# Four-layer graph network: x first and in halves, constants moved off TensorE, and new orders of all engines

## What was changed

- x of graph 0 is loaded in two halves, the first of them ahead of all else, and rounded in halves. The edge factors come as full rows of 128 equal values (56 KB) and no longer as two columns of them. The edge product on TensorE stands behind the first adjacency products.
- The constant of the last relation is taken out of the maximum: it is subtracted from the other six relations' constants and added on GpSimd to the bias `rel_b`, so that the rank product of layer 0 has 768 columns and not 896.
- The bias of the GIN's second product is added to x2 on GpSimd; the matmul that brought it goes.
- The rows of the distance product lie in tiles of 128 partitions with zeros below, which GpSimd writes at the start; before, they had 36 partitions.
- The order of the steps is new on all engines; ScalarE's warm-up of its Exp table moves from the start to the third norm.

```diff

@@ -57,9 +57,12 @@
-ROW_AT, COL_AT, ONE_AT = 0, 64, 20
+ROW_AT, COL_AT, ONE_AT = 0, 64, 32
 BLOCKS = [0, 1, 3, 4, 2, 5, 6]
+
+
+NRANK = (NREL - 1) * C
@@ -79,6 +82,7 @@
 NB = BCOLS["gin2"][1]
+NROW = BCOLS["se"][1]
 NBIAS = NB + N
@@ -91,6 +95,7 @@
 AT_PARTS = ((range(0, 1), range(1, 2), range(2, 3), range(3, 4)), (range(0, HT), range(HT, T)))
+X_PARTS = ((range(0, HT), range(HT, T)), (range(0, T),))
 PARTS_BEFORE = (0, len(AT_PARTS[0]))
@@ -137,7 +142,7 @@
         bias_sb = sb("bias_sb", [P, NBIAS])
-        rel_b = bias_sb[:, NB:].rearrange("p (t c) -> p t c", t=T)
+        gin_b2, rel_b = bias_sb[:, NROW:NB], bias_sb[:, NB:].rearrange("p (t c) -> p t c", t=T)
         const_sb = sb("const_sb", [P, NCONST])
@@ -150,10 +155,11 @@
         gate_bias = sb("gate_bias", [P, 2])
-        rows_f = sb("rows_f", [P, NREL * C])
-        rows_hi = sb("rows_hi", [P, NREL * C], F16)
-        rank_rel = sb("rank_rel", [P, NREL * C], F16)
-        rank_b, bias_hi = sb("rank_b", [P, NB], F16), sb("bias_hi", [P, NB], F16)
+        rows_f = sb("rows_f", [P, NRANK])
+        rows_hi = sb("rows_hi", [P, NRANK], F16)
+        rank_rel = sb("rank_rel", [P, NRANK], F16)
+        last_const = sb("last_const", [P, C])
+        rank_b, bias_hi = sb("rank_b", [P, NROW], F16), sb("bias_hi", [P, NROW], F16)
         ones = sb("ones", [P, P], F16)
@@ -221,7 +227,8 @@
             b.feat_cols = own("feat_cols", [P, T, P], BF16)
-            b.left_rows, b.right_rows = own("left_rows", [KD, N], BF16), own("right_rows", [KD, N], BF16)
+            b.dist_rows = own("dist_rows", [P, 2, N], BF16)
+            b.left_rows, b.right_rows = b.dist_rows[:, 0], b.dist_rows[:, 1]
@@ -240,7 +247,7 @@
                               .rearrange("p (r c) -> p r c", r=NREL) for k in range(2))
-        edge_f_sb, edge_ones = sb("edge_f", [REL, NREL, 2]), sb("edge_ones", [REL, P])
+        edge_ones = sb("edge_ones", [REL, P])
@@ -350,14 +358,16 @@
-            def x_load(g):
-                sp.dma_start(graph[g].x_in, x[g].rearrange("(t p) c -> p t c", p=P)).then_inc(x_loaded[g], 16)
+            def x_load(g, part):
+                t = slice(X_PARTS[g][part][0], X_PARTS[g][part][-1] + 1)
+                sp.dma_start(graph[g].x_in[:, t], x[g].rearrange("(t p) c -> p t c", p=P)[:, t])\
+                    .then_inc(x_loaded[g][part], 16)
...
             def edges_load(k):
-                sp.dma_start(*((edge_w_sb, edges[0]), (edge_f_sb[:], edges[1][:, :, 0:2]))[k]).then_inc(s["edges_loaded"], 16)
+                sp.dma_start(*((edge_w_sb, edges[0]), (edge_sb, edges[1]))[k]).then_inc(s["edges_loaded"], 16)
@@ -373,10 +383,10 @@
                 rows = slice(ONE_AT, ONE_AT + 2)
-                sp.dma_start(bias_sb[rows, 0:NB], biases[rows, 0:NB]).then_inc(s["bias_rows_loaded"], 16)
+                sp.dma_start(bias_sb[rows, 0:NROW], biases[rows, 0:NROW]).then_inc(s["bias_rows_loaded"], 16)
             def rel_b_load():
-                sp.dma_start(bias_sb[:, NB:], biases[:, NB:]).then_inc(s["rel_b_loaded"], 16)
+                sp.dma_start(bias_sb[:, NROW:], biases[:, NROW:]).then_inc(s["rel_b_loaded"], 16)
@@ -458,6 +469,10 @@
+            def distance_zeros(g):
+
+                nc.gpsimd.memset(graph[g].dist_rows[:], 0.0).then_inc(s["memsets_done"], 1)
+
             def idents():
@@ -499,8 +514,28 @@
+            def gin_bias():
+                pool.wait_ge(s["rel_b_loaded"], 16)
+                step(p.tensor_scalar(gin_b2, gin_b2, SX, 1.0, ALU.mult, ALU.mult))
+
+            def x2_and_bias(g):
+
+                b = graph[g]
+                pool.wait_ge(s["x2_lo_done"], g + 1)
+                stepped()
+                p.tensor_tensor(b.x2, b.x2, gin_b2.unsqueeze(1).to_broadcast([P, T, C]), ALU.add)\
+                    .then_inc(s["x_bias_done"], 1)
+
+            def relation_bias():
+
+                pool.wait_ge(s["rel_b_loaded"], 16)
+                pool.wait_ge(s["rel_rows_done"], 3)
+                step(p.tensor_tensor(rel_b, rel_b, last_const[:].unsqueeze(1).to_broadcast([P, T, C]), ALU.add))
+                stepped()
+
             def x_and_bias(g):
-                pool.wait_ge(x_loaded[g], 16)
+                for loaded in x_loaded[g]:
+                    pool.wait_ge(loaded, 16)
                 pool.wait_ge(s["rel_b_loaded"], 16)
@@ -627,9 +663,10 @@
-            def x_hi(g):
-                act.wait_ge(x_loaded[g], 16)
-                hi_from(graph[g].x[0], graph[g].x_in, SX).then_inc(s["x_hi_done"], 1)
+            def x_hi(g, part):
+                t = slice(X_PARTS[g][part][0], X_PARTS[g][part][-1] + 1)
+                act.wait_ge(x_loaded[g][part], 16)
+                hi_from(graph[g].x[0][:, t], graph[g].x_in[:, t], SX).then_inc(s["x_hi_done"], 1)
@@ -646,19 +683,28 @@
                                         (slice(2 * C, 4 * C), first[:, 2 * C:], MASK_COL),
-                                        (slice(4 * C, NREL * C), second[:, 0:3 * C], MASK_ONE)):
+                                        (slice(4 * C, NRANK), second[:, 0:2 * C], MASK_ONE)):
                     ins = nc.scalar.activation(rows_f[:, cols], src, ACT.Copy, scale=mask_sb[:, mask:mask + 1])
...
+            def relation_last():
+
+                last, rows = graph[1].bank[3][:, 2 * C:3 * C], slice(ONE_AT, ONE_AT + 2)
+                act.wait_ge(s["edge_psum"], 2)
+                act.wait_ge(s["rel_rows_done"], 1)
+                hi_from(tiles(rows_f[rows, 0:4 * C]), last[rows].unsqueeze(1).to_broadcast([2, T, C]), -SW)\
+                    .then_inc(s["rel_rows_done"], 1)
+                hi_from(last_const[:], last, 1.0).then_inc(s["rel_rows_done"], 1)
+
             def bias_rows():
...
                 act.wait_ge(s["bias_rows_loaded"], 16)
-                hi_from(bias_sb[:, 0:NB], bias_sb[:, 0:NB], SW).then_inc(s["bias_scaled"], 1)
+                hi_from(bias_sb[:, 0:NROW], bias_sb[:, 0:NROW], SW).then_inc(s["bias_scaled"], 1)
...
                 act.wait_ge(s["shift_rows_done"], 1)
-                hi_from(bias_hi[:], bias_sb[:, 0:NB], 1.0).then_inc(s["bias_hi_done"], 1)
+                hi_from(bias_hi[:], bias_sb[:, 0:NROW], 1.0).then_inc(s["bias_hi_done"], 1)
@@ -786,7 +832,8 @@
                 act.wait_ge(s["featT_psum"], g + 1)
-                hi_from(graph[g].left_rows[:], graph[g].bank[3].bitcast(BF16)[0:KD, 0:N], 1.0)\
+                act.wait_ge(s["memsets_done"], MEMSETS + g + 1)
+                hi_from(graph[g].left_rows[0:KD], graph[g].bank[3].bitcast(BF16)[0:KD, 0:N], 1.0)\
                     .then_inc(s["left_done"], 1)
@@ -902,14 +951,17 @@
             def zero_biases():
-                v.memset(bias_sb[:, 0:NB], 0.0).then_inc(s["bias_zeroed"], 1)
+                v.memset(bias_sb[:, 0:NROW], 0.0).then_inc(s["bias_zeroed"], 1)
...
                 dve.wait_ge(s["edges_loaded"], 2 * 16)
-                v.tensor_tensor(edge_sb, edge_w_sb, edge_f_sb[:, :, 0:1].to_broadcast([REL, NREL, C]), ALU.mult)\
+                v.tensor_tensor(edge_sb, edge_w_sb, edge_sb, ALU.mult)\
                     .then_inc(s["edge_scaled"], 1)
+                dve.wait_ge(s["edge_scaled"], 2)
+                v.tensor_tensor(edge_sb[:, 4:6], edge_sb[:, 4:6], edge_sb[:, 6:7].to_broadcast([REL, 2, C]),
+                                ALU.subtract).then_inc(s["edge_scaled"], 1)
@@ -931,7 +983,7 @@
             def relation_rows_hi():
-                dve.wait_ge(s["rel_rows_done"], 1)
+                dve.wait_ge(s["rel_rows_done"], 2)
                 rows_at.append(step(v.tensor_copy(rows_hi[:], rows_f[:])))
@@ -948,7 +1000,7 @@
                 dve.wait_ge(s["bias_hi_done"], 1)
-                less_hi(rank_b[:], bias_hi[:], bias_sb[:, 0:NB]).then_inc(s["rank_done"], 1)
+                less_hi(rank_b[:], bias_hi[:], bias_sb[:, 0:NROW]).then_inc(s["rank_done"], 1)
@@ -970,12 +1022,12 @@
                 first = graph[0]
-                dve.wait_ge(s["x_hi_done"], 1)
+                dve.wait_ge(s["x_hi_done"], 2)
                 lo_from(first.x[1], first.x_in, first.x[0], SX).then_inc(x_lo_done[0], 1)
...
                 last = graph[GRAPHS - 1]
-                dve.wait_ge(s["x_hi_done"], GRAPHS)
+                dve.wait_ge(s["x_hi_done"], 3)
                 lo_from(last.x[1], last.x_in, last.x[0], SX).then_inc(x_lo_done[GRAPHS - 1], 1)
@@ -1158,6 +1210,7 @@
                 dve.wait_ge(s["gin_psum"], g + 1)
+                dve.wait_ge(s["x_bias_done"], GRAPHS + g + 1)
                 norm_at[g, 2] = step(v.scalar_tensor_tensor(out=b.y3, in0=tiles(b.bank[3]), scalar=DOWN,
@@ -1178,7 +1231,8 @@
                 dve.wait_ge(s["featT_psum"], g + 1)
-                v.tensor_copy(graph[g].right_rows[:], graph[g].bank[3].bitcast(BF16)[KD_RIGHT:KD_RIGHT + KD, 0:N])\
+                dve.wait_ge(s["memsets_done"], MEMSETS + g + 1)
+                v.tensor_copy(graph[g].right_rows[0:KD], graph[g].bank[3].bitcast(BF16)[KD_RIGHT:KD_RIGHT + KD, 0:N])\
                     .then_inc(s["right_done"], 1)
@@ -1393,10 +1450,10 @@
```

(70 more changed lines are left out.)

167 lines of the change are left out of this document (77 added, 90 removed).

## The computation

```python
def _L0_gnn_ref(features, A1, A2, W, W_edges, b):
    ...
    A_fwd = [A1, A2, shifted]
    A_list = A_fwd + [jnp.swapaxes(a, 1, 2) for a in A_fwd]
    A_list.append(eye)
    ...
    HW = jnp.einsum('bnf,rfo->rbno', features, W[:, :F]) + jnp.einsum('rd,rdo->ro', W_edges, W[:, F:])[:, None, None, :]
    AHW = jnp.einsum('rbnm,rbmo->rbno', A, HW)
    out = jnp.max(AHW, axis=0) + b
def _L1_gnn_ref(...):          # GCN: two adjacency layers with batch norms and a skip
    h = _bn(x, bn1_gamma, bn1_beta, bn1_mean, bn1_var)
    out = _lrelu(_gcn(h, adj, w1, b1))
    out = _bn(out, bn2_gamma, bn2_beta, bn2_mean, bn2_var)
    out = _lrelu(_gcn(out, adj, w2, b2))
    skip = _gcn(h, adj, w_skip, b_skip)
    return out + skip
def _L2_gnn_ref(x, adj, eps, W1, b1, W2, b2):      # GIN
    aggregated = jnp.einsum('bnm,bmd->bnd', adj, x)
    h = (1.0 + eps) * x + aggregated
    h = jax.nn.relu(h @ W1 + b1)
    return h @ W2 + b2
def _L3_gnn_ref(...):          # conv branch, message branch, GRU
    h = jax.nn.relu(_bn(_conv1d(xc, conv1_w, 0), ...))
    x_conv = jnp.transpose(jax.nn.relu(_bn(_conv1d(h, conv2_w, 8), ...) + xc), (0, 2, 1))
    s = x @ w_se.T + b_se
    sq = jnp.sum(s * s, axis=-1)
    dist = sq[:, :, None] + sq[:, None, :] - 2.0 * jnp.einsum('bnd,bmd->bnm', s, s)
    A = jnp.exp(-dist) * mask
    x_nmp = jnp.einsum('bnm,bmd->bnd', A, jax.nn.relu(x @ w_msg.T + b_msg))
    ...                        # GRU over [x_conv, x_nmp] and x
x = _layernorm(x + _L0_gnn_ref(x, adj, adj, ...), axis=-1)
x = _layernorm(x + _L1_gnn_ref(x, adj, ...), axis=-1)
x = _layernorm(x + _L2_gnn_ref(x, adj, ...), axis=-1)
x = _layernorm(x + _L3_gnn_ref(x, mask=adj, ...), axis=-1)
```

## Baseline

| what | value |
|---|---|
| time, median of 3 runs | 126.67 us (126.64 to 127.93) |
| span of the profiled execution, slowest core (its own trace) | 125.5 us |
| PE, TensorE matmul busy | 110.0 us (88%), 770 instructions |
| DVE, VectorE busy | 96.5 us (77%), 272 instructions |
| ACT, ScalarE busy | 77.8 us (62%), 175 instructions |
| POOL, GpSimd busy | 53.9 us (43%), 103 instructions |
| DMA, mean over the span | 60 GB/s, 7.50 MB |

### Profiler output for the unedited kernel

One profiled execution on the slowest core, in us unless ns is written; L12 is line 12 of the kernel. 1 busy time (PEld: TensorE's weight loads), 2 busy tenths in 40 slices (PEclk: granted clock), 3 DMA queues, 4 the chain that ended last, 5 costly groups with the idle time before them and its releaser, 6 DMA issues.

```text
span 125.5 us, 2315 instructions; the slowest of 8 cores (123.9 to 125.5 us)
## 1 busy us (share of the span) xinstructions
PE 110.0 (88%) x770; PEld 67.7 (54%) x770; DVE 96.5 (77%) x272; ACT 77.8 (62%) x175; POOL 53.9 (43%) x103
## 2 busy tenths in 40 slices
PE   6929999999999999999867789999999999999510
PEld 2305864565655545635543349885678555468300
DVE  1345799999999978797999984949644498579992
ACT  4038497972408458569586589078999564365452
POOL 8009880840141040552940007894799985000000
PEclk9985599999999999999999999999999999999975
DMA  0989999950000000000000000000000000000014
GB/s 19 178 222 315 285 296 322 347 190 11 0 3 8 0 0 0 0 0 0 5 0 0 0 0 8 0 0 0 0 5 0 0 0 5 0 0 0 0 48 122
DMA packets 4991, 7.50 MB, mean 60 GB/s; under 512 B 482, under 2 KB 2786, under 8 KB 4852
## 3 DMA queue, kind: packets, MB, share of 16 engines
q1 hardware_dynamic: 4980, 7.36, 19.7%
HBM read 6.83 MB, written 0.52 MB: 59 GB/s over the span
## 4 chain that ended last, share of the span: by engine, by line
PE 63%; DVE 17%; ACT 5%; DMA 5%; POOL 3%; issue 2%; SPq 1%; ACTq 0%; DVEq 0%
PE psum L1351 20%; PE psum L1341 7%; PE psum L1342 6%; PE psum L1346 5%; PE psum L1347 5%; DMA row<-in_x_dram 5%; PE psum L1429 3%; DVE stats L1002 2%; PE psum L1388 2%; PE psum L1372 2%; PE psum L1335 2%; DVE row L1066 2%; PE psum L1337 2%; PE psum L1336 2%; PE psum L1757 1%
## 5 line engine op out<-in xcount | busy, mean ns | idle before, releaser
L1346 PE MATMUL psum<-h_hi,w_hi 128*128 128x256 f16 (+1 forms) x52 | 11.8, 273 | 0.0
L1347 PE MATMUL psum<-h_hi,w_lo 128*128 128x256 f16 (+1 forms) x52 | 11.7, 272 | 0.0
L417 POOL TENSOR_TENSOR w_lo<-w_raw,w_hi 128x512 f16<-128x512 f32 (+2 forms) x5 | 6.2, 1247 | 12.8 <-ACT w_hi L601 7.3
L695 ACT ACTIVATE pair_hi<-row,shift,rstd 128x128 f16<-128x128 f32 x16 | 6.6, 482 | 6.4 <-POOL shift L499 5.1
L1341 PE MATMUL psum<-at_hi,pair_hi 128*128 128x512 f16 x24 | 9.1, 380 | 1.2 <-ACT pair_hi L695 0.7
L417 POOL TENSOR_TENSOR a_lo<-a_in,a_hi 128x512 f16<-128x512 f32 x8 | 9.5, 1219 | 0.5 <-ACT a_hi L601 0.5
L1351 PE MATMUL psum<-at_hi,pair_lo 128*128 128x512 f16 x32 | 9.2, 379 | 0.0
L1342 PE MATMUL psum<-at_lo,pair_hi 128*128 128x512 f16 x24 | 9.1, 379 | 0.0
L1066 DVE TENSOR_REDUCE row<-psum 128x128 f32<-128x896 f32 x8 | 8.6, 1081 | 0.4 <-PE psum L1351 0.2
L1187 DVE SCALAR_TENSOR_TENSOR a_in<-psum,at_in 128x512 f32<-128x512 f32 x8 | 5.4, 684 | 3.4 <-ACT psum L795 3.3
L1372 PE MATMUL psum<-zeros 128*128 128x512 f16 x16 | 6.9, 585 | 1.2 <-DVE zeros L902 1.2
(11 more groups left out here) (259 smaller groups left out, 361.1 us busy)
## 6 DMA issues: line engine op xcount, KB each, us to landing
w_raw<-in_weights_dram SPq DMA_DIRECT2D x1, 1088.0 KB, 15.5
at_in<-in_adjT_dram SPq DMA_DIRECT2D x4, 256.0 KB, 6.5
a_in<-in_adj_dram SPq DMA_DIRECT2D x2, 512.0 KB, 9.7
at_in<-in_adjT_dram SPq DMA_DIRECT2D x2, 512.0 KB, 10.9
w_raw<-in_weights_dram SPq DMA_DIRECT2D x1, 642.0 KB, 12.2
...
```

The source lines that it names most:

```text
L417: return nc.gpsimd.tensor_tensor(dst, src, hi, ALU.subtract)
L695: nc.scalar.activation(dst[:, t], src[:, t], ACT.Identity, scale=b.rstd[k][:, t:t + 1], bias=b.shift[k][:, t:t + 1]).then_inc(s[done], 1)
L1346: nc.tensor.matmul(dst, weights[0], hi, start=start, stop=False)
L1347: nc.tensor.matmul(dst, weights[1], hi, start=False, stop=False)
```

## Timing with the edit

Run time went up by 0.67%.

The changed kernel takes 128.07 us (median of 10 runs, 127.80 to 128.31). In the same comparison the kernel before takes 127.27 us (10 runs; the 126.67 us given ahead are the median of the first three). The ratio is 1.0067, with a 95% interval of 1.0044 to 1.0090: the change costs 0.8 us.

The account below looks back on a forecast made before the run. Inputs were taken to bound the kernel until about 24 us, then a nearly full TensorE. Gains of 0.9 us (start), 0.6 us (clock), 0.4 us (products) and 0.4 us (gaps) sum to 2.3 us: 124.4 us, range 122.4 to 126.8 us.

Parts of the forecast that it names:

- The first product: First adjacency product on TensorE: start at about 6.5 us, not 9.73 us, with half of x and the first quarter sent first.
- those 3 us: Earlier first product: only 0.9 us gained, as transposes need the last adjacency quarter and the bytes ahead are the same.
- VectorE was full from 16 to 20 us: TensorE and VectorE both full there, so their start and their amount of work count; no separate size given.
- a way to be slower: Orders put work ahead of late inputs: edge products and relation rows hold ScalarE's queue before the second graph's work; 128.2 us.
- The clock was to fall for less time: Low granted clock from 8 to 12 us was to shorten, as the idle gap before it shrinks: 0.6 us gained.
- The products taken off TensorE: Two GIN bias products and a third of eight relation bias products: 0.8 us, half hidden by VectorE's load, so 0.4 us.
- the closed gaps of 60 to 70 us: New orders may close some of TensorE's 2.3 us of idle time there: 0.4 us gained.
- The strongest way to slower: Work put ahead of late inputs makes VectorE run later through its full stretch: 128.2 us; chance of slower 0.11.
- The waits named: ScalarE's queue held by edge products and relation rows; VectorE waiting for POOL's added sums; within the 128.2 us case.

## Review

### Why the prediction was wrong

The prediction was 124.4 us, 1.8% faster than the 126.67 us known then. The kernel became 0.67% slower (interval 0.44 to 0.90%): 128.07 us against 127.27 us.

The main cause is the new order ahead of the first norm, the first layer norm of graph 0. With the old order put back there alone, and everything else of the change kept, the kernel took 0.9995 of the kernel before (0.9961 to 1.0029), where the whole change takes 1.0067 (1.0044 to 1.0090). What that order does is seen in VectorE's full stretch, from its first rest of a transposed tile to the first norm. It took 21.0 us on the median core before and 23.15 us after. Among cores whose clock was full in the start and with the new parts in both, it took 20.35 us with the old order and 23.07 us with the new one (medians of five cores each, those with the old order from two runs). So the first norm came at 35.98 us and not at 34.85 us on the median core, although the work ahead of it had started earlier.

The second loss is a fall of TensorE's granted clock to the 1.2 GHz level at 65 to 72 us. Five of eight cores have it after the change and none before, and it costs such a core 1.22 us. With the old front order it was seen on two cores. How the 0.8 us divide between the longer stretch and this fall stays open. In the profiled execution the core that ended last had both, with a first norm 0.65 us later than on the core that ended last before, and only 0.26 us more behind that norm, since the fall's 1.22 us met a saving of 0.98 us.

Point by point:

- The first product was to start at about 6.5 us. Right: 6.75 us on the median core, 8.63 us before.
- Of those 3 us, 0.9 us were to arrive. This step failed. At the transposes they did arrive (11.11 us, 12.09 us before), although the full rows of edge factors add 56 KB to the bytes ahead of the last adjacency quarter, which the prediction took as the same. And the lead was still 1.55 us at the first relation product. At the first norm it was gone, 1.13 us behind. The prediction saw that VectorE was full from 16 to 20 us and concluded that what counts there is when it starts and how much it has. It then counted only the start. On the core where both kernels begin the stretch at 13.5 us, the stretch grew by 2.19 us: 0.65 us of idle time, most of it for the edge rows, 0.47 us of work on those rows that had run earlier in free time, and about 1.0 us in which two instructions stood behind GpSimd's.
- The edge product was moved from a place where TensorE waited for x (5.3 to 7.1 us) to one behind the transposes (14.2 to 16.0 us). The prediction had this only as a way to be slower. Moved back alone, it did not help: in two placings the kernel took 1.0053 and 1.0100 of the kernel before. In the first, ScalarE's passes over the rows came in the way of the adjacency; in both, VectorE waited elsewhere. How the loss divides among the steps of the front order stays open.
- The clock was to fall for less time, worth 0.6 us. This failed as well. The first half came true: the granted clock of 6 to 18 us was full on five of eight cores, where it had been full on one. The gain did not come, since the fall had cost the kernel before hardly anything (its stretch was 20.7 to 21.2 us with a clock of 0.72 or 0.86 there, and 21.9 us on the one core with a full clock). And five cores now have a fall at 65 to 72 us instead, where it costs 1.22 us: from the first norm to the end 87.33 us with it and 86.10 us without.
- The products taken off TensorE were to be worth 0.4 us and the closed gaps of 60 to 70 us another 0.4 us. The size is near, as a core without the late fall takes 0.98 us less behind the first norm, but that is luck, as the gain lies elsewhere. Those products and gaps all lie ahead of the second GIN sum, and from the first norm to that sum only 0.07 us were gained (42.32 to 42.25 us). TensorE's idle time from 60 to 70 us stayed as it was (2.3 to 3.0 us on the cores before, 2.4 to 3.1 us on the three cores without a fall there after). The other 0.92 us came behind that sum (44.77 to 43.85 us), in the last layer, on which the prediction put nothing. It is also a joint gain and not the sum of two: there the new parts under the old orders took 44.60 us, the new orders without the parts 45.08 us. As whole kernels the first was 1.3% slower than before, with the GIN sum waiting 1.2 us for GpSimd's bias, and the second 2.8% slower.
- The strongest way to slower was said to be VectorE running later through its full stretch, at 128.2 us, with a chance of 0.11. That happened, and the kernel took 128.07 us, but the number is in part luck: this way named neither the late fall of the clock nor the time saved behind the norm, and the measured time holds both. The waits named were only partly those seen, too. VectorE waited for the edge rows on ScalarE (0.32 to 1.58 us), and GpSimd's added work held it by collisions and not by a wait for sums.
